# Value bias by a one-row product, the value copy on ScalarE, context means in the lead-in, weight casts in four parts

### What is the reference?

```python
q = jnp.einsum('oc,bct->bot', Wq, target) + bq[None, :, None]
k = jnp.einsum('oc,bcs->bos', Wk, source) + bk[None, :, None]
v = jnp.einsum('oc,bcs->bos', Wv, source) + bv[None, :, None]
...  # 16 heads of 8
dot = jnp.einsum('bhdt,bhds->bhts', q, k) / math.sqrt(HEAD_DIM)
amap = jax.nn.softmax(dot, axis=-1) * mask
out = jnp.einsum('bhts,bhds->bhdt', amap, v)
...
x = x + attention(layernorm(x), ctx)
x = x + mixture_of_experts(layernorm(x))
# states: s = sigmoid(decay) * s + (ctx @ W_in.T + b_in), over the 128 rows of ctx
summary = jnp.mean(states @ W_out.T + b_out, axis=1, keepdims=True)
x = x + layernorm(layernorm(x) + summary) * gamma + beta
x = x + key_lookup_and_mlp(layernorm(x))
```

### What does the change do?

The bias of the values is added in the accumulator by a product of a row of ones with the bias row; the copy to `v_wide` goes from VectorE, slot 5, to ScalarE, slot 6. The context means, before two batches in each of eight steps, go to the steps ahead of the first batch, into the bank of `sums`, and are copied out once. The weights for them are made on VectorE ahead of the loop. Loads of the lead-in are reordered, with the table rows earlier. A weight piece is cast in four parts in slots 6, 7 and, in the next step, 0 and 1. The diff, cut:

```diff
 PIECES = 10
-PIECE_PARTS = 3
-PART_SLOTS = (5, 6, 7)
-MEAN_STEPS = NB // 2
+PIECE_PARTS = 4
+PART_SLOTS = (6, 7, 0, 1)
 SUMS_SLOT = 6
...
         all_sums = sums[:].rearrange("p g t -> p (g t)")
-        two_means = shared[:, 1, 0:2 * C].rearrange("p (c e) -> p c e", c=C)
+        mean_slots = {(-3, 2): range(0, 6), (-2, 0): [6], (-2, 1): [7], (-2, 3): [8], (-2, 4): [9], (-2, 5): [10],
+                      (-2, 6): [11], (-2, 7): [12], (-1, 0): [13], (-1, 1): [14], (-1, 3): [15]}
         turned_c = scores_t[:, 1, 0:C * EXPERTS].rearrange("p (c e) -> p c e", c=C)
-        table_cuts = [(scores_t[:, 2], [w["table_down"][:, a, 0] for a in range(2)]),
+        table_cuts = [(scores_t[:, 0], [w["table_down"][:, a, 1] for a in range(2)]),
                       (turned_c, [w["centroids"][:, a] for a in range(2)]),
-                      (scores_t[:, 0], [w["table_down"][:, a, 1] for a in range(2)])]
+                      (scores_t[:, 2], [w["table_down"][:, a, 0] for a in range(2)])]
         cells = flat.rearrange("p (n x) -> p n x", x=16)
...
             sp.dma_start(decay[:], dram["L1_xattn_decay"].partition_broadcast(P)).then_inc(s["decay_in"], 16)
-            sp.dma_start(bv_rows[:], dram["L0_xattn_bv"].partition_broadcast(P)).then_inc(s["bv_in"], 16)
+            sp.dma_start(bv_row[:], dram["L0_xattn_bv"].rearrange("(o d) -> o d", o=1)).then_inc(s["bv_in"], 16)
             x_chunk(1)
...
                         sp.dma_start(proj_rows[:, i], dram[name].rearrange("(k p) d -> p k d", p=P)).then_inc(s["proj_in"], 16)
-                    for c in (2, 3):
-                        context_chunk(c)
-                        x_chunk(c)
+                    context_chunk(2)
+                    sp.dma_start(rows[:, 0:TABLE_K], dram["L1_ffn_down_embed"].rearrange("(k p) d -> p k d", p=P)).then_inc(s["rows_in"], 16)
+                    sp.dma_start(rows[0:EXPERTS, TABLE_K], dram["L0_ffn_centroids"]).then_inc(s["rows_in"], 16)
+                    context_chunk(3)
+                    x_chunk(2)
+                    x_chunk(3)
                 if k == -3:
...
                         sp.dma_start(biases[:, i, :], dram[name].rearrange("(o d) -> o d", o=1)).then_inc(s["proj_bias_in"], 16)
-                    sp.dma_start(rows[:, 0:TABLE_K], dram["L1_ffn_down_embed"].rearrange("(k p) d -> p k d", p=P)).then_inc(s["rows_in"], 16)
-                    sp.dma_start(rows[0:EXPERTS, TABLE_K], dram["L0_ffn_centroids"]).then_inc(s["rows_in"], 16)
                 if k == SUMMARY_STEP + 2:
...
                         pe.wait_ge(s["sums_evac"], n)
+                    elif g == 0:
+                        pe.wait_ge(s["mean_t"], 1)
                 for r in range(4):
...
                     pe.wait_ge(s["x1"], n - 1)
-                mean_products(n - 1)
+                mean_projections(n - 1)
+                if n == 0:
+                    pe.wait_ge(s["bv_in"], 16)
+                    pe.wait_ge(s["one"], 2)
                 for st in range(ST):
-                    mm = pe.matmul(shared[:, 0, st * P:(st + 1) * P], context[:, n, st * P:(st + 1) * P], w_qkv[:, 2, :], start=True, stop=True)
+                    pe.matmul(shared[:, 0, st * P:(st + 1) * P], context[:, n, st * P:(st + 1) * P], w_qkv[:, 2, :], start=True, stop=False)
+                    mm = pe.matmul(shared[:, 0, st * P:(st + 1) * P], ones[:], bv_row[:], start=False, stop=True)
                 mm.then_inc(s["v_mm"], 1)
 
-            def mean_products(k):
-
-                if 0 <= k < MEAN_STEPS:
-                    if k == 0:
-                        pe.wait_ge(s["weight"], 2)
-                    for e in range(2):
-                        b = 2 * k + e
-                        pe.wait_ge(s[f"ctx_in{b // CHUNK_B}"], 16)
-                        for c in range(C):
-                            pe.matmul(two_means[:, c, e:e + 1], context[:, b, c * P:(c + 1) * P], weight[:], start=True, stop=True)
+            def mean_projections(k):
+
                 if k == MIDDLE_STEP:
-                    pe.wait_ge(s["mean_t"], MEAN_STEPS)
+                    pe.wait_ge(s["mean_t"], 1)
                     pe.wait_ge(s["proj_bias_in"], 32)
...
                 if k == SUMMARY_STEP:
-                    pe.wait_ge(s["mean_t"], MEAN_STEPS + 1)
+                    pe.wait_ge(s["mean_t"], 2)
                     for c in range(C):
...
 
+            def context_means(batches):
+                for b in batches:
+                    pe.wait_ge(s[f"ctx_in{b // CHUNK_B}"], 16)
+                    if b == 0:
+                        pe.wait_ge(s["weight"], 2)
+                    for c in range(C):
+                        mm = pe.matmul(all_sums[:, c * NB + b:c * NB + b + 1], context[:, b, c * P:(c + 1) * P], weight[:], start=True, stop=True)
+                    if b == LAST:
+                        mm.then_inc(s["mean_mm"], 1)
+
             def late(k, j):
...
 
+                context_means(mean_slots.get((k, j), []))
                 if k == -2 and j in (2, 3):
...
                     mm.then_inc(s["proj_turned"], 1)
-                if k == -1 and j < C:
-                    if j == 0:
+                if k == -1 and j in (1, 2):
+                    if j == 1:
                         pe.wait_ge(s["rows_in"], 32)
...
                     for kk in range(TABLE_K):
-                        mm = pe.transpose(table_cuts[2 * j][0][:, kk * P:(kk + 1) * P], rows[:, kk, j::C], t["ident"][:])
+                        mm = pe.transpose(table_cuts[2 * j - 2][0][:, kk * P:(kk + 1) * P], rows[:, kk, 2 - j::C], t["ident"][:])
                     mm.then_inc(s["table_turned"], 1)
-                    if j == 0:
+                    if j == 1:
                         for c in range(C):
...
 
+            def value_out(n):
+                k = n - 1
+                act.wait_ge(s["v_mm"], n + 1)
+                if n == 0:
+                    act.wait_ge(s["wide"], 2)
+                if n >= 2:
+                    act.wait_ge(s["av_done"], 4 * (n - 2) + 4)
+                if k == MIDDLE_STEP:
+                    act.activation(middle_t[:].rearrange("p c b -> p (c b)"), shared[:, 1, 0:C * NB], ACT.Copy).then_inc(s["mean_t"], 1)
+                if k == SUMMARY_STEP:
+                    act.activation(summary[:], shared[0:NB, 1, :], ACT.Copy).then_inc(s["summary"], 1)
+                dst = v_wide[:, n % 2, :, 0:HEADS * 32].rearrange("p s (h c) -> p s h c", c=32)[:, :, :, 16:16 + HD]
+                act.activation(dst, shared[:, 0, :].rearrange("p (s h d) -> p s h d", s=ST, h=HEADS), ACT.Copy).then_inc(s["v_done"], 1)
+
             def weights_high(i, at):
...
                         cast.then_inc(s["piece_high"], 1)
-                else:
+                elif at < len(cuts):
                     src, dst, scale = cuts[at]
...
                     act.activation(proj_cols[:, i].rearrange("p c d -> p (c d)"), scores_t[:, i], ACT.Copy).then_inc(s["proj_cols"], 1)
-                if k == -1 and j in (0, 1):
-                    for i, (src, dst) in list(enumerate(table_cuts))[2 * j:2 * j + 2]:
+                if k == -1 and j == 5:
+                    act.wait_ge(s["mean_mm"], 1)
+                    act.activation(mean_t[:].rearrange("p c b -> p (c b)"), all_sums[:, 0:C * NB], ACT.Copy).then_inc(s["mean_t"], 1)
+                if k == -1 and j in (1, 2):
+                    for i, (src, dst) in list(enumerate(table_cuts))[2 * j - 2:2 * j]:
                         act.wait_ge(s["table_turned"], i + 1)
...
                     b, i = turned_pair(k, j)
+                    if j == SUMS_SLOT and on(k + 1):
+                        value_out(k + 1)
                     if j == SUMS_SLOT and on(k):
...
                         normalise(k + 6)
-                    if j in PART_SLOTS and 1 <= k <= PIECES:
-                        weights_high(k - 1, PART_SLOTS.index(j))
+                    if j in PART_SLOTS:
+                        at = PART_SLOTS.index(j)
+                        i = k - 1 - at // 2
+                        if 0 <= i < PIECES:
+                            weights_high(i, at)
                     late(k, j)
...
             dve.memset(one[:], 1.0).then_inc(s["one"], 1)
+            dve.memset(ones[:], 1.0).then_inc(s["one"], 1)
             dve.memset(runs[:, 0:1], 1.0).then_inc(s["runs"], 1)
...
 
-            def value_out(n):
-                dve.wait_ge(s["v_mm"], n + 1)
-                if n == 0:
-                    dve.wait_ge(s["bv_in"], 16)
-                    dve.wait_ge(s["wide"], 2)
-                if n >= 2:
-                    dve.wait_ge(s["av_done"], 4 * (n - 2) + 4)
-                k = n - 1
-                if 0 <= k < MEAN_STEPS:
-                    dve.tensor_copy(mean_t[:, :, 2 * k:2 * k + 2], two_means).then_inc(s["mean_t"], 1)
-                if k == MIDDLE_STEP:
-                    dve.tensor_copy(middle_t[:].rearrange("p c b -> p (c b)"), shared[:, 1, 0:C * NB]).then_inc(s["mean_t"], 1)
-                if k == SUMMARY_STEP:
```

(21 more changed lines are left out.)

### Where does the old version spend its time?

The page is one execution under the profiler, slowest core; times in us unless marked ns, Lnnn a source line. Parts: engine busy times, 40 slices in busy tenths (PEclk is TensorE's granted clock), DMA queues, the critical chain, the costliest instruction groups (busy, mean ns, idle before and its releaser), DMA issues.

```text
span 803.7 us, 14805 instructions
## 1 busy us (share of the span) xinstructions
PE 699.5 (87%) x5653; PEld 410.2 (51%) x5653; DVE 557.6 (69%) x1192; ACT 448.6 (56%) x801; POOL 305.4 (38%) x232
## 2 busy tenths in 40 slices
PE   3478888888877768999999999899999897899996
PEld 2133343334432224766766666666666464566664
DVE  4888889787799827644699469847948764565545
ACT  2146888777776757754765675656454423243331
POOL 3001655654430014554486449444734312122220
PEclk9857789776799998999999999999999999999999
DMA  4632334223322013001000000100000000000000
GB/s 138 202 97 80 85 97 127 84 78 98 100 66 57 6 53 112 2 1 47 1 1 23 25 1 2 46 1 2 2 1 1 1 27 0 1 27 1 27 1 27
DMA packets 38926, 35.12 MB, mean 44 GB/s; under 512 B 6180, under 2 KB 34376, under 8 KB 38728
## 3 DMA queue, kind: packets, MB, share of 16 engines
q1 hardware_dynamic: 38856, 34.17, 14.2%
HBM read 25.49 MB, written 8.68 MB: 43 GB/s over the span
## 4 chain that ended last, share of the span: by engine, by line
PE 44%; DVE 13%; ACT 3%; issue 3%; POOL 0%; DVEq 0%; ACTq 0%; POOLq 0%
PE ps_o L1157 12%; PE ps_h L1138 11%; PE ps_h L1199 7%; PE ps_o L1213 2%; PE ps_turn L1199 2%; PE ps_o L1240 2%; PE ps_turn L1225 2%; DVE act_h L1569 2%; PE ps_side L1172 1%; DVE w L1695 1%; ACT w L1406 1%; DVE mix_stats L1581 1%; PE ps_turn L1232 1%; DVE gate_rows L1557 1%; DVE y L1607 1%
## 5 line engine op out<-in xcount | busy, mean ns | idle before, releaser
L665 DVE TENSOR_REDUCE neg_max<-scores 128x2 f32<-128x512 f32 x256 | 162.5, 681 | 17.7 <-PE scores L343 15.9
L548 ACT ACTIVATE probs<-scores_t 128x512 f32<-128x512 f32 x256 | 139.2, 599 | 58.3 <-PE scores_t L359 56.0
L1827 POOL TENSOR_TENSOR hidden<-act_h,hidden 128x512 f16<-128x512 f32 (+1 forms) x100 | 119.9, 1200 | 128.0 <-ACT hidden L1373 127.7
L1157 PE MATMUL ps_o<-w,hidden 128*128 128x256 f16 x1056 | 131.6, 273 | 0.0
L1138 PE MATMUL ps_h<-x_t,w 128*128 128x512 f16 x528 | 128.3, 379 | 0.0
L1569 DVE TENSOR_TENSOR act_h<-act_h,gates 128x512 f32<-128x512 f32 x88 | 71.8, 816 | 73.4 <-ACT act_h L1362 71.5
L1157 PEld LDWEIGHTS ps_o<-w,hidden 128*128 128x128 f16 x1056 | 103.2, 98 | 24.8
L1362 ACT ACTIVATE act_h<-ps_h,b 128x512 f32<-128x512 f32 x88 | 60.7, 690 | 86.5 <-PE ps_h L1138 85.8
L389 PE MATMUL sums<-probs,v_wide 128*32 128x256 f32 x1024 | 91.4, 448 | 8.4 <-ACT probs L548 8.2
L1833 POOL TENSOR_TENSOR hidden<-act_h,hidden 128x512 f16<-128x512 f32 x32 | 38.3, 1198 | 143.6 <-ACT hidden L1394 143.6
L343 PE MATMUL scores<-stack 25*128 25x256 f16 x512 | 59.4, 316 | 36.4 <-DVE neg_max L665 26.2
(11 more groups left out here) (209 smaller groups left out, 1094.9 us busy)
## 6 DMA issues: line engine op xcount, KB each, us to landing
parts_room<-part SPq DMA_DIRECT2D x48, 128.0 KB, 2.0
stack<-parts_room SPq DMA_DIRECT2D x64, 96.0 KB
stage<-in_L_ffn_routed_w_dram SPq DMA_DIRECT2D x8, 704.0 KB, 4.4
x<-in_x_dram SPq DMA_DIRECT2D x4, 512.0 KB, 7.6
context<-in_ctx_dram SPq DMA_DIRECT2D x4, 512.0 KB, 7.6
summary<-summary_room SPq DMA_DIRECT2D x1, 2048.0 KB, 7.4
out_dram<-x SPq DMA_DIRECT2D x8, 256.0 KB, 2.2
stage<-in_L_ffn_gate_w_dram SPq DMA_DIRECT2D x4, 256.0 KB, 3.2
```

What stands on the lines that cost most here:

```text
L548: act.activation(probs[:, (4 * n + g) % 3, r], scores_t[:, (16 * n + u) % 3, :].rearrange("p (s t) -> p s t", s=ST), ACT.Exp, scale=HD ** ...
L665: dve.tensor_reduce(neg_max[:, n % 2, at:at + ST], scores[:, score_bank(n, u), :].rearrange("p (s t) -> p s t", s=ST), AX.X, ALU.max, nega ...
L1157: mm = pe.matmul(ps_o[:, q // 2, q % 2, :], hidden[0:rows, n % BUFS, a, q * P:(q + 1) * P], rhs, start=(i == 0 and k == 0 and q % 2 == 0), ...
L1827: pool.tensor_tensor(hidden[0:rows, n % BUFS, 1], act_h[0:rows, n % BUFS], hidden[0:rows, n % BUFS, 0], ALU.subtract).then_inc(s["h_low"], 1)
```

### What were the times without the change?

| | |
|---|---|
| Median of 3 runs | 802.85 us (802.84 to 806.43) |
| Profiled execution | 805.46 us, span 803.7 us |
| TensorE busy | 699.5 us, 87% |
| VectorE busy | 557.6 us, 69% |
| ScalarE busy | 448.6 us, 56% |
| GpSimd busy | 305.4 us, 38% |
| First instruction of the second phase on the chain that ended last | 297.8 us |

### What happened to the run time?

Slower: a run takes 2.6% more time than it did.

The changed kernel takes 823.94 us, median of 4 runs (822.01 to 828.83), against 802.85 us; the ratio is 1.0261, 95% interval 1.0231 to 1.0291. It is slower by 2.6%.

What follows compares the result with a forecast made beforehand. In the attention phase VectorE was taken as the limit at clock 1.00, TensorE at 0.71. Gains of 5 us (value copy), 2 (wait) and 1 (lead-in), less 1 (ScalarE), gave about 7 off 802.85: 796 us, 787 to 806.

Steps and rivals of the forecast that it cites:

- On TensorE two trades roughly cancel.: TensorE: mean products (6.0 us busy) move to the lead-in, one-row products of 6 to 10 us come; net about nothing.
- The value copy leaves VectorE: Slot 5: 16 copies of 0.415 us leave VectorE; 0.3 us counted in each of 16 steps, 5 us gained.
- 1 us for ScalarE: ScalarE's slot 6 grows by a copy ahead of the evacuation of the sums; 1 us given back.
- 2 of the 7.4 us: VectorE waited 7.4 us for the value product ahead of four mean copies; 2 us of that gained.
- 1 us of the lead-in: Ahead of the pipeline: a 1.62 us wait for the table rows goes; 1 us counted as gain.
- The way to the other side: Casts stall ScalarE about 1 us in ten steps, one-row products lengthen TensorE's steps; 810 us; slower was given 0.14.

### Why was the prediction wrong?

It forecast 796 us (787 to 806); the kernel takes 823.94 us. The main cause is the product that adds the values' bias: with it left out (so that no bias is added), and all else as changed, the kernel took 804.25 us, ratio to the kernel before 0.9999 (0.9968 to 1.0031) against 1.0261 (1.0231 to 1.0291). That is 20 us between the medians, 21 us by the ratios: the whole loss. Below, a step is one pass of the pipeline, with one batch coming out, a slot one of its eight parts, and an undisturbed step one in which the granted clock was 1.00.

- **"On TensorE two trades roughly cancel."** The forecast set the one-row products that come against the mean products that leave the loop, and put their sum at nothing. This step failed, in the size and in the place. The size first: it took 32 one-row products of about 0.3 us, and read the 32 recorded mean products in a window of 160 us as all of them. A float32 product is recorded as two instructions, so there are 64 of each kind, four one-row and eight mean products in a step that has them; the mean products of that window were those of four steps, and all 64 were busy 11.1 us, nearly twice the 6.0 us that were read. The one-row products, 37 recorded with 11.4 us, come to about 20 us for 64 (an estimate at that rate), where 6 to 10 us were forecast. A one-row product has a single row to contract and is as dear as a full one: its loads took 238 ns against 243 ns for the 128-row loads of the value product, and its matrix instructions 396 ns against 404 ns. Of the loads, the Trainium skill says in "TensorE: Matmul & The Clock Gate", section "LDWEIGHTS (loading the stationary operand)", that their time goes by the columns, not by the contraction dimension; the trace agrees, with 238 and 243 ns for 128 columns each. So the value product of slot 5 more than doubled, from 0.71 to about 1.7 us at clock 1.00.
- **Where it stands.** In its sum the forecast counted the products as busy time only, in an engine with room (10.48 of 13.87 us busy in an undisturbed step). But the scores of the same slot stand behind them in TensorE's order, and VectorE's maxima had 0.23 us of waiting there without the products and 1.15 us with them. From 60 to 300 us the maxima stood idle 28.9 us without the products and 49.7 us with them, nearly all of it for scores. The undisturbed step is 13.82 us without and 14.83 us with them: 1.01 us, which would be 16 us over 16 steps. With VectorE copying the values the same products cost 1.02 us, 13.42 against 14.44.
- **The price is not the same everywhere, and the rest is only located.** The profiled executions with and without the products differ by 24.5 us (spans of 823.5 and 799.0 us, the latter the shortest of its ten runs): 4.4 us ahead of the first addition to x (80.38 against 76.01 us), 20.9 us in the 15 steps behind it, and 0.8 us less after them. Ahead of the first addition the values of batch 0 took 2.96 us with the products and 1.22 us without, so 1.7 us more, at a place where a full value product takes 1.22 us and not the 0.71 us of an undisturbed step. In the steps, those at 0.71 to 0.72 of the granted clock took 17.9 to 18.0 us with the products, and steps at 0.78 to 0.82 took 15.6 to 16.3 us without. The products alone, added to the kernel before, cost the undisturbed step only 0.57 us (14.44 against 13.87), yet the kernel took 833.25 us (1.0319, 1.0196 to 1.0442). So an undisturbed step does not give the whole price, and why the clock is granted as it is stays open.
- **"The value copy leaves VectorE", worth 5 us, less 1 us for ScalarE.** Failed in sign. VectorE is busy 0.2 us less in a step, yet with the copy on ScalarE the step is longer, 13.82 against 13.42 us without the products, 14.83 against 14.44 us with them: 0.4 us lost where 0.3 us was to be won. On VectorE the 0.41 us copy filled time until the next scores: without it the maxima wait 0.23 us ahead of the next pair and 0.33 us ahead of the one after. On ScalarE it stands ahead of the evacuation of the sums, for which TensorE then waited 0.63 us; with the copy on VectorE its wait at that place was 0.28 us, and ended with VectorE's copy. With everything of the values undone the kernel took 798.47 us (0.9941, 0.9904 to 0.9977), with the copy on ScalarE, and no bias added, 804.25 us (0.9999, 0.9968 to 1.0031): about 0.6% lost, the two intervals overlapping a little.
- **"2 of the 7.4 us" that VectorE waited ahead of the mean copies.** The direction held. With the means in the lead-in and the casts in four parts, the values as before, the ratio is 0.9941, near 5 us, for both changes together. An undisturbed step that held mean products fell from 14.38 to 13.82 us; there TensorE's wait ahead of the transposes of the sums ended with VectorE's copy (0.34 us), so no cast was last. A step without mean products fell as well, from 13.87 to 13.42 us; there TensorE had waited 0.70 us for the evacuated sums, with a weight cast ahead of them in slot 5 on ScalarE, and then waited 0.28 us, for VectorE's copy. So the casts, which the forecast gave no gain, may have brought as much as the means. What each of them is worth is read from the traces and was not tested alone.
- **1 us of the lead-in.** Not shown. The wait of 1.62 us for the table rows went, but the second half of the tables is turned a slot later, and the first turned scores start at 51.80 us, 49.71 us before. They start at 51.38 us with the values' part undone too. That does not settle the lead-in: with the values' part undone the first addition to x came at 75.05 us, against 75.76 us before, though the turned scores had started later.
- **The way to the other side, 810 us.** It named the casts as the main loss and the longer steps of TensorE as a companion. The casts in three parts as before gave 820.87 us (1.0215, 1.0143 to 1.0287), not distinct from the change; the companion was nearly all of it, and the loss was three times the 7 us that this way allowed.

### What carries over to other kernels?

Price a product that adds a bias like a product with as many columns and a full contraction, with its load and every instruction that it is recorded as, and ask what stands behind it in TensorE's order: spare busy share did not hide it here, as another engine waits for the next product. Before taking work off the engine that seems to bound a loop, look at the idle time right behind it; work that ends just as its next input arrives costs little there, and can cost more on the engine it is moved to. When a row counts instructions in a window, divide by the steps in the window and check that number with the program. One undisturbed step is not the whole price: here it gave 9 us of a loss of over 15 us in one kernel, and 16 of 20 us in another.

### What did the runs show of the hardware?

A float32 product with one contracted row costs as much as one with 128: 396 ns and 404 ns for the recorded halves, 238 and 243 ns for their loads (120 to 280 us of the changed kernel).

The time goes with the mean granted clock in some kernels and not in others. The changed kernel with half of the one-row products took 811.25 us at 0.957 and 821.25 to 821.80 us at 0.908 to 0.931. The full change took 822.01 us at 0.924 and 825.25 us at 0.943. Without the products it had 0.938 to 0.965 and 800.78 to 806.81 us, with the 801.86 us run at 0.946 and the 806.81 us run at 0.955. Halving the products gave back half of their price in an undisturbed step, but only 2.5 us of the median, and the intervals of the two ratios overlap (1.0170 to 1.0267 and 1.0231 to 1.0291).

The clock column is not to be trusted at the start of these traces. The value product of batch 0, at 53.56 us of the changed kernel without one-row products, took 1.22 us while the column reads 1.00; the same product took 0.71 us in a step at 1.00, and 1.22 us at 51.67 us of the kernel before, where the column reads 0.50. So the mean granted clocks of the changed kernels come out somewhat high, and those of two kernels compare only roughly.
